# Float receiver numbers from a DRAM table, and a later place for the sums and the finish, in a graph-attention kernel

## What was changed

Four things. (1) `dst` is loaded as one block of 125 x 1,650 early, copied to float on DVE into the space of `tbuf`, and stored as a float table in DRAM; `dst_wide` is float and is loaded from it. (2) Each sum on PE comes one slot later. (3) The finish comes one slot later: `attended` in slot 5, `moments` in slot 6, `inverse_std` at the start of ACT's slot 7. (4) `maxima_over_partitions` runs in slot 2 before the mish instead of behind the reduction.

```diff
-SUM_NEXT = {5: [0], 6: [1], 7: [2, 3]}
-SUM_LAST = {0: [4], 1: [5], 2: [6], 3: [7]}
+SUM_NEXT = {6: [0, 1], 7: [2]}
+SUM_LAST = {0: [3], 1: [4], 2: [5], 3: [6], 4: [7]}
...
+        dst_dram = nc.dram_tensor("dst_table", [E], F32).ap()
...
-        dst_wide = sb("dst_wide", [P, 2, CAP], I32)
+        dst_wide = sb("dst_wide", [P, 2, CAP])
...
+        dst_f = tbuf[0:GN, :, :].rearrange("p k f -> p (k f)")[:, 0:EP]
...
-                sp.dma_start(dst_wide[:, b, :], dst[bass.ds(start, CAP)].unsqueeze(0).to_broadcast([P, CAP]))\
+                sp.dma_start(dst_wide[:, b, :], dst_dram[bass.ds(start, CAP)].unsqueeze(0).to_broadcast([P, CAP]))\
...
+            by_part = dst.rearrange("(p j) -> p j", j=EP)
+            sp.dma_start(dst_all, by_part).then_inc(s_dall, 16)
...
             load_edges(0, 0)
...
+            sp.wait_ge(s_dst_f, 1)
+            sp.dma_start(dst_dram.rearrange("(p j) -> p j", j=EP), dst_f).then_inc(s_dtable, 16)
             sp.wait_ge(s_table, 16 * 2 * len(TABLE_STORES))
+            sp.wait_ge(s_dtable, 16)
             load_wide(0, 0)
-            by_part = dst.rearrange("(p j) -> p j", j=EP)
-            sp.dma_start(dst_all, by_part).then_inc(s_dall, 16)
...
                 act.wait_ge(z_ready, at(w, g))
+                if g == 0 and not there(w - 1):
+                    act.wait_ge(s_dtable, 16)
...
+                    if g == 7 and there(w - 2):
+                        inverse_std(w - 2)
...
-                    if g == 6 and there(w - 2):
-                        inverse_std(w - 2)
...
+                elif done == NB - 1:
+                    dve.wait_ge(s_dall, 48)
+                    nc.vector.tensor_copy(dst_f, dst_all).then_inc(s_dst_f, 1)
...
-                if g == 4 and there(w - 2):
+                if g == 5 and there(w - 2):
                     attended(w - 2, b, k - 1, part)
-                if g == 5 and there(w - 2):
+                if g == 6 and there(w - 2):
                     moments(w - 2, b, k - 1, part)
...
                     all_messages(w, b, g)
+                    if g == 2 and there(w - 1):
+                        maxima_over_partitions(w - 1)
                     aside(w, b, k, g, 0)
...
                     if g == 0 and there(w - 1):
                         maxima_in_partitions(w - 1, 1 - b)
-                    if g == 2 and there(w - 1):
-                        maxima_over_partitions(w - 1)
```

More of the change, by code:

```diff
@@ L182, in gat_kernel @@
         dst_all = flatZ[0:GN, J * D:J * D + EP].bitcast(I32)
-        flat_wide = dst_wide[:, :, :].rearrange("p b f -> p (b f)").bitcast(F32)
+        flat_wide = dst_wide[:, :, :].rearrange("p b f -> p (b f)")
         xs_stage = flat_wide[0:GN, 0:J * D].rearrange("p (j d) -> p j d", d=D)
+        dst_f = tbuf[0:GN, :, :].rearrange("p k f -> p (k f)")[:, 0:EP]
         fall = onehot[0:GN, :, :, :].rearrange("p o t n -> p (o t n)")[:, 0:EP - 1]
@@ L209, in gat_kernel @@
         s_dall = sem("s_dall")
+        s_dst_f = sem("s_dst_f")
+        s_dtable = sem("s_dtable")
         s_pool = sem("s_pool")
@@ L634, in _ @@
                     sp.dma_start(x_all[lo:hi, a:z, :], xw[lo:hi, a:z, :]).then_inc(s_xall[c], 16)
+            by_part = dst.rearrange("(p j) -> p j", j=EP)
+            sp.dma_start(dst_all, by_part).then_inc(s_dall, 16)
+            sp.dma_start(next_first[0:GN - 1, :], by_part[1:GN, 0:1], allow_slow_non_contiguous=True)\
+                .then_inc(s_dall, 16)
+            sp.dma_start(next_first[GN - 1:GN, :], by_part[GN - 1:GN, EP - 1:EP], allow_slow_non_contiguous=True)\
+                .then_inc(s_dall, 16)
             load_edges(0, 0)
```

## The program it belongs to

```python
sent  = nodes[senders] @ Ws + Ws_b
e_att = sent + edges @ We + We_b
recv  = nodes[receivers] @ Wr + Wr_b
logits  = mish(e_att + recv) @ attn_w + attn_b            # per edge and head
seg_max = segment_max(logits, receivers)
w   = exp(logits - seg_max[receivers])
w   = w / segment_sum(w, receivers)[receivers]
out = layernorm(x + segment_sum(w * e_att, receivers))
```

## Baseline

| What | before |
|---|---|
| median of 3 runs | 2595.18 us |
| the profiled execution: its own time / its span | 2594.88 / 2592.9 us |
| mean granted TensorE clock | 0.828 |
| DVE busy | 2127.9 us, 82% |
| PE busy | 1790.1 us, 69% |
| ACT busy | 1742.2 us, 67% |
| POOL busy | 1628.1 us, 63% |

### Profiler output for the unedited kernel

How to read it: one execution, slowest core, us unless ns; L and a number is a source line. 1 busy time by engine, 2 the same in 40 slices (tenths; PEclk the granted TensorE clock), 3 DMA queues, 4 the chain that set the end, 5 groups by cost and what they waited for, 6 DMA issues and landing times.

```text
span 2592.9 us, 42512 instructions
## 1 busy us (share of the span) xinstructions
PE 1790.1 (69%) x11986; PEld 1683.7 (65%) x11986; DVE 2127.9 (82%) x4349; ACT 1742.2 (67%) x2717; POOL 1628.1 (63%) x1640
## 2 busy tenths in 40 slices
PE   5476776776767766776776677676776767667766
PEld 4466666666766666666666666666766666666665
DVE  2578888888888878888888888888888887988888
ACT  1476767767767767767767677677677666677764
POOL 1566666666666666666666666666666666666661
PEclk9778888878888888878878878888888888888877
DMA  7633343343343343343343343343343343344330
GB/s 209 210 109 115 112 173 122 112 170 124 112 168 127 113 166 127 113 164 129 112 163 130 112 158 136 113 159 135 112 158 137 112 155 139 112 149 144 113 116 17
DMA packets 114811, 347.24 MB, mean 134 GB/s; under 512 B 47245, under 2 KB 74116, under 8 KB 101228
## 3 DMA queue, kind: packets, MB, share of 16 engines
q1 hardware_dynamic: 60418, 239.37, 24.7%
q0 software_dynamic: 52224, 107.06, 14.0%
q10 hardware_dynamic: 2142, 0.49, 0.1%
HBM read 337.04 MB, written 9.74 MB: 134 GB/s over the span
## 4 chain that ended last, share of the span: by engine, by line
DVE 57%; issue 18%; another core or an unknown queue 11%; PE 9%; DVEq 2%; ACTq 1%; ACT 1%; DMA 1%; SPq 0%
DVE Z L1193 9%; DVE tbuf L1126 8%; DVE onehotT L1090 8%; DVE onehot L1098 8%; DVE tbuf L1117 8%; DVE Z L1109 5%; DVE logit L1132 3%; PE ps_sum L806 3%; PE ps_z L794 2%; PE ps_z L793 2%; DVE ps_ends L1156 1%; DVE ends_max L1167 1%; PE ps_z L747 1%; DVE item_pen L1153 1%
## 5 line engine op out<-in xcount | busy, mean ns | idle before, releaser
L711 POOL DMA_INDIRECT gath<-xs_table,src_i x1632 | 1627.1, 997 | 914.7 <-issue 447.1
L793 PE MATMUL ps_z<-we_sb,edgeT 128*128 128x128 f32 x3264 | 773.2, 323 | 91.8 <-issue 78.1
L806 PE MATMUL ps_sum<-Z,onehot 128*128 128x132 f32 x3264 | 538.7, 311 | 429.9 <-issue 251.1
L794 PE MATMUL ps_z<-xr_buf,onehotT 128*128 128x128 f32 x3264 | 759.8, 319 | 56.1 <-issue 54.8
L806 PEld LDWEIGHTS ps_sum<-Z,onehot 128*128 128x128 f32 x3264 | 472.8, 217 | 471.2 <-issue 319.8
L793 PEld LDWEIGHTS ps_z<-we_sb,edgeT 128*128 128x128 f32 x3264 | 621.2, 235 | 118.3 <-issue 113.4
L794 PEld LDWEIGHTS ps_z<-xr_buf,onehotT 128*128 128x128 f32 x3264 | 618.7, 234 | 61.9 <-issue 61.6
L891 ACT COPY edgeT<-ps_edgeT 128x512 f32<-128x512 f32 x408 | 239.8, 588 | 516.3 <-remote 453.4
L1109 DVE TENSOR_TENSOR Z<-ps_z,gath 128x512 f32<-128x512 f32 x408 | 279.7, 686 | 370.3 <-remote 346.5
L899 ACT ACTIVATE tbuf<-Z,c_zmax 128x512 f32<-128x512 f32 x408 | 294.6, 722 | 170.6 <-DVE Z L1109 112.0
L780 PE MATMUL ps_edgeT<-ident,edge_buf 128*128 128x128 f32 x1632 | 291.4, 305 | 46.5 <-issue 45.7
(11 more groups left out here) (103 smaller groups left out, 720.5 us busy)
## 6 DMA issues: line engine op xcount, KB each, us to landing
edge_buf<-in_edge_attr_dram SPq DMA_DIRECT2D x51, 2048.0 KB
dst_wide<-in_dst_dram SPq DMA_DIRECT2D x51, 2048.0 KB
gath<-xs_table,src_i POOLq DMA_INDIRECT x1632
xr_buf<-xr_table SPq DMA_DIRECT2D x51, 64.0 KB
xr_in<-xr_table SPq DMA_DIRECT2D x51, 64.0 KB
x_in<-in_x_dram SPq DMA_DIRECT2D x51, 64.0 KB
out_dram<-y_out SPq DMA_DIRECT2D x51, 64.0 KB
xs_table<-dst_wide SPq DMA_DIRECT2D x2, 896.0 KB
```

The costliest lines, as they stand in the source:

```text
L711: nc.gpsimd.indirect_dma_start(gath[:, t, :], None, xs_dram, bass.IndirectOffsetOnAxis(ap=src_i[:, b, t:t + 1], axis=0))\
L793: nc.tensor.matmul(ps_z[q][:, j, :], edgeT[:, q, j, :], we_sb[:, :], start=True, stop=False)
L794: mm = nc.tensor.matmul(ps_z[q][:, j, :], onehotT[:, g % NR, j, :], xr_buf[:, b, :], start=False, stop=True)
L806: mm = nc.tensor.matmul(ps_sum[:, 0:ZC], onehot[:, g % NO, t - a, :], Zv[:, b, t, :], start=(t == 0), stop=(t == T - 1))
```

## Expected

The prediction took VectorE (DVE) to bound the steady part and summed 2595 - 10 (compare) - 12 (PE's waits) + 2 (start) = 2575 us, range 2490 to 2608.

## Measured

The edit hardly moved the run time (+0.23%).

The changed kernel takes 2602.28 us (median of 16 runs, 2597.48 to 2608.69), the kernel before 2596.04 us (17 runs, 2593.14 to 2598.37). The ratio is 1.0023, with a 95% interval from 1.0015 to 1.0031: slower by a quarter of a per cent. The two profiled executions of the table lie 8.9 us apart, a little more than the medians (6.2 us).

The account below looks back on a forecast made before the run.

Parts of the forecast that it names:

- That DVE bounds the steady part: Steady part: VectorE (DVE) sets the time, with 57% of the chain of waits, busy some 5.2 us of each 6.4 us slot.
- That PE's waits for the messages would go and give 12 us: Later sums: PE's 82.5 us of waits at L1193 go, the 70.3 us for the maxima shrink; about 12 us gained.
- the wait for the finish: PE's wait at L1212, 76.1 us: claimed to stay, since sums and finish move together.
- That float would bring the compare to 683 ns: One-hot compare at L1090: float takes it from 707 ns only to its neighbours' 683 ns, 24 ns x 408, 10 us gained.
- The other half of this step: Compare at L1090: likelier that the stride of its source, read 128 bytes apart, holds its time, not the type.
- the estimate worked out from one compare of 128 elements and one of a single element: Compare at L1090: from 268 ns and 194 ns, 512 contiguous floats would take 490 ns; 408 times 217 ns is 89 us.
- The fast case of about 2500 us: Compare at L1090: if type alone set the rate, most of 89 us would show; no chance of its own given.
- That the start would cost 2 us: Kernel start: one more store and landing before the first spread adds 2 us.
- The way to the other side: Compare stays 707 ns, moved finish delays ScalarE and PE half a microsecond per window, start some 5 us longer: 2615 us; slower 0.20.

## Review

### Why the prediction was wrong

Forecast was a gain of about 20 us, to 2575 us, from a DVE that was taken to bound the kernel: 10 us from the compare, 12 us from PE's shorter waits, less 2 us for a longer start. Measured were 2602 us, 6 us more than before.

**The main cause.** The loss comes from the placing of the steps: sums and finish a slot later, the maxima over partitions earlier in their slot. With the placing alone and int32 numbers the ratio to the kernel before was 1.0021 (1.0011 to 1.0030), the whole loss; with the float table alone 1.0002 (0.9992 to 1.0011). The placing moves waits and removes none on balance: in front of the sums and of the step that turns the item maxima back PE lost 205 us of idle time, and in front of the maxima's ends, the z products and the edge transposes it gained 215 us. Putting the finish back one slot in the changed kernel, and nothing else, gave 0.9999 (0.9990 to 1.0009), so the loss was there only with its later place. With the later sums alone beside it, that wasn't enough: that kernel measured 1.0005, and the earlier maxima alone 1.0007, neither clear of no change. In which slot the microseconds are lost is not settled. The end of the kernel is a small part at most: from the last add to the end it takes 38.0 us after and 36.2 us before, but 37.4 us with the float table alone, which moves no step.

**That DVE bounds the steady part.** This was the step that failed, and the whole sum rested on it: time taken from DVE's work, or from what it is kept waiting by, was counted in full as time of the kernel. DVE was 57% of the chain of waits and is busy 82% of the span, but little of the time taken from its work comes off the kernel's. With the compare of the changed kernel made to read neighbouring floats (so that rows were spread wrongly) it took 490 ns instead of 709 ns and 89.5 us of DVE's work were gone. The kernel took 2624.51 us against 2624.54 us for the kernel before, a ratio of 1.0004 (0.9994 to 1.0014), where the changed kernel has 1.0023: some 5 of the 89.5 us came off. DVE's idle time before the add of the gathered rows was 470.0 us in that kernel, against 336.5 us in the changed one. The profile had a hint: 38% of the chain, as "issue" (18%), an unknown queue (11%) and PE (9%), doesn't run through DVE's work, and 370 us of idle time before the add were read as a side matter. What bounds the steady part in DVE's place stays open.

**That PE's waits for the messages would go and give 12 us.** They went: 82.5 us before, 0.3 us after. But PE walks its program in order, and a wait that goes lets it reach the next one sooner. The idle time grew before the ends of the maxima (38.8 to 163.2 us), and the wait for the finish in front of a window's first sum was 120.3 us instead of 76.1 us. The forecast had this last wait as unchanged, since sums and finish move together. That it takes up what others held fits the run in which the maxima alone were moved: there it was 120.5 us, with the finish in its old place. Single traces of one placing differ by as much, though (76.1 us before, 33.3 us with the float table alone). The gain of 12 us didn't come.

**That float would bring the compare to 683 ns.** It took 709 ns (707 ns before), so 10 us of the sum were 0. The other half of this step was right: the distance of the source's elements keeps the float compare slow, and the change of type alone did nothing. With neighbouring floats it took 490 ns in the mean (451 to 621, median 477). That this is to the nanosecond the estimate worked out from one compare of 128 elements and one of a single element is in part luck. The fast case of about 2500 us fails on both counts: type alone didn't set the rate, and even with a fast compare the time didn't follow.

**That the start would cost 2 us.** It cost nothing: the first add starts at 84.5 us in both traces. The copy to float took 1.01 us of DVE, between adds of the start that wait for PE.

**The way to the other side.** The one that was given, a compare that stays at 707 ns, ScalarE and PE held by the moved finish in slots 6 and 7, and a longer start, has the right direction and two right parts: the compare stayed, and with the finish put back the loss was gone. Its size, 2615 us, was three times too large: the start cost nothing, and ScalarE's wait for the finish's moments grew by 9 us in all (15.5 to 24.7 us), not by half a microsecond in each of 51 windows.

### What to carry to other kernels

An engine that is 57% of the chain and 82% busy need not be the bound: take work from it in a trial, even one with wrong results, before counting its nanoseconds. Where two engines wait for each other at several places in each round, slack given at one place can be spent at the next; add up the idle time before every group of the waiting engine, before and after, and not only of the one that was meant. And look at a second trace of the same placing before reading anything into one wait.

### What the runs showed of the hardware

**A compare's rate depends on how its source lies.** 512 floats at a distance of 128 bytes took 709 ns, 512 neighbouring ones 490 ns, into the same tile. The Trainium skill, in VectorE: DVE Perf Modes, section What auto-detection actually checks, says that a one-source instruction between SBUF tensors takes a mode of two elements a cycle if the outermost dimensions are even or equal, and names no distance for 4-byte elements. By that rule both layouts, each four rows of 128 elements, should be equally fast. The measurement differs and decides: the distance mattered. Whether neighbouring int32 numbers are as fast was not run.

**PE's signals come late by its records.** In the kernel whose compare reads neighbouring floats, a stretch of the timeline (start us, us, engine, line; in brackets the idle time before):

```profile
1307.49 0.39 PE L801 MATMUL ps_z<-xr_buf,onehotT 128*128 128x128 f32 x2
...
1307.71 0.60 PE L787 MATMUL ps_edgeT<-ident,edge_buf 128*128 128x128 f32 x4
...
1308.15 1.07 PE L813 MATMUL ps_sum<-Z,onehot 128*128 128x132 f32 x8
...
1309.05 0.38 PE L800 MATMUL ps_z<-we_sb,edgeT 128*128 128x128 f32 x2
...
1309.80 0.39 PE L801 MATMUL ps_z<-xr_buf,onehotT 128*128 128x128 f32 x2 [0.37 <-issue]
...
1309.99 0.69 DVE L1121 TENSOR_TENSOR Z<-ps_z,gath 128x512 f32<-128x512 f32 x1 [2.50 <-remote]
...
1310.05 0.59 ACT L898 COPY edgeT<-ps_edgeT 128x512 f32<-128x512 f32 x1 [2.36 <-remote]
```

The group's last z product is shown as ended at 1307.88 us, and yet DVE's add and ACT's copy, which both wait for it, start 2.1 us later and 0.06 us apart. The copy needs no gathered rows, so these aren't what both waited for; the transposes that it also needs are shown as ended at 1308.31 us. This is no single case. Counted over that trace, the add and the copy resume within 0.15 us of each other in 198 of the 200 waits of the add over 1 us, and 452.6 of the 470.0 us of idle time before the add lie behind the recorded end of the z product; 355.9 of 370.3 us in the kernel before, 323.3 of 336.5 us after. The add resumes where the signal is recorded (within 0.2 us in all 169 of its waits over 0.3 us in the kernel before). In the kernel before 57% of the recorded z signals come over 1 us behind the modelled end (median of those 4.8 us), after the change 60%, and at most 31 later matmul records had started by then in either. So most of what reads as "remote", DVE's largest wait, is time in which PE's records say that the work is done and the signal isn't there. Whether PE was in truth still at work, and so bounds more of the kernel than its records show, or the signal was held back, no run here shows.

**PE issues slowly in stretches.** In the kernel before, from 1340.70 to 1346.37 us, PE started one record, a weight load or a matmul in turn, every 0.71 us, with nothing waited for that the profile shows. Stretches of four or more such starts stand 16 times in that trace and 30 times after the change, but 15 times with the placing alone and 48 times with the finish put back, so they don't follow the time. Their cause isn't shown.

**After a long wait PE falls to its lower clock.** In the changed kernel PE stood 4.27 us before the ends of the maxima. It went on with groups of two matmuls of 0.38 to 0.39 us for 0.8 us (granted clock 0.96 from 1309.19 to 1310.00 us), then they were 0.63 to 0.64 us long (0.59 from 1316 to 1320 us), and 0.39 us again further on (0.97 from 1320 to 1323 us). The two lengths go with the levels of 2.4 and 1.2 GHz:

```profile
1309.19 0.38 PE L821 MATMUL ps_ends<-ident,row_max 128*4 128x128 f32 x2 [4.27 <-issue]
...
1310.64 0.63 PE L801 MATMUL ps_z<-xr_buf,onehotT 128*128 128x128 f32 x2
...
1320.17 0.39 PE L801 MATMUL ps_z<-xr_buf,onehotT 128*128 128x128 f32 x2
```

The mean granted clock fell with the placing. On one chip it was 0.834 over 33 runs of the kernel before, 0.835 with the float table alone, 0.830 with the maxima alone, 0.820 with sums and finish later and 0.815 with the whole placing; on the other 0.835 before, 0.831 with the finish put back and 0.801 with neighbouring floats. That the lower clock, and not the waits, costs the 0.2% was not tested apart. Against it as the only cause speaks that sums and finish later have nearly as low a clock (0.820) and no clear loss. PE's busy time doesn't decide it: it fell from 1790.1 to 1784.1 us with the change, and is 1786.6 us with the placing alone against 1780.4 us with the float table alone.
